# Attention's sums turned, inverted and widened on VectorE in 32x32 blocks instead of through TensorE and ScalarE

## The chip, the cores and the metric

One Trainium2 chip, one of its cores. The metric is the device time of one execution in microseconds (us). The engines named below are TensorE (PE in the profile, its weight loads PEld), VectorE (DVE), ScalarE (ACT), GpSimd (POOL) and SyncE (SP, which issues DMAs).

## The reference

Two layers of a transformer-like block run over 4 pictures of 16x16 tokens with 192 channels (1024 tokens). The first layer has a mixture of experts in the place of attention (stage A) and a second mixture (stage B); the second layer has attention (stage C) and a third mixture (stage D). The change lies in stage C. Cut to what matters there:

```python
attn = jnp.einsum('bqd,bkd->bqk', q * scale, k)              # 4 pictures x 12 heads, 256 queries x 256 keys
attn = (attn.reshape(B * nh, H, W, H, W) + rel_h[:, :, :, :, None] + rel_w[:, :, :, None, :]).reshape(B * nh, HW, HW)
probs = jax.nn.softmax(attn, axis=-1)
out = probs @ v                                              # a head has 16 channels
out = out.reshape(B, nh, H, W, hd).transpose(0, 2, 3, 1, 4).reshape(B, H, W, C)
x = x + out @ proj_w + proj_b
```

After that each token is normalised over its channels and goes to two of eight experts (stage D).

## The kernel before

The program is written by hand for each engine: every engine has its own list of instructions, they run in that order, and semaphores (`wait_ge`, `then_inc`) hold them to one another. There is no scheduler; the order in the code is the order on the engine.

Attention works in 12 steps (`STEPS`), each of four heads of one picture; three steps make a picture. In this text a step has these parts, in the order in which TensorE issues them. Step k is the round k of the loop `for k in range(STEPS)`.

- S0 and S1 (`scores`, line 1059): the raw scores of two heads each, of the *next* step's heads, into the three PSUM banks `s_banks`.
- A0 and A1 (`scores_across`, line 1082): the scores again, of this step's heads, with keys on partitions and each query's maximum already taken off. ScalarE turns each into exponentials (line 738).
- back (`over_back`, line 1113): two transposes that bring the inverted sums of the softmax, widened to 32 columns a head, back into the layout in which they are multiplied.
- V (`values`, line 1097): the exponentials times the values, of the *previous* step. Four heads stand at partitions 0, 32, 64 and 96 of the bank `o_bank`, each with 16 channels and in the 17th row the sum of its exponentials, for 256 queries in the columns.
- sums (`sums_across`, line 1106): two transposes of a copy of that result, so that the sums come to lie in columns.
- M (`maxima_across`, line 1069): four transposes of the next step's maxima, into `tail_bank`.
- project (`project`, line 1120): once per picture, the 12 matmul instructions that multiply the normalised heads by the projection, in steps 6 and 9 and twice behind the loop.

On VectorE a step has max0 to max3 (`maxima`, line 1477: the negated maximum of one head, each as soon as its scores are there), less (`less_max`, line 1483: maxima onto the queries, which A0 of the next step waits for), recip (`over_sums`, line 1488: one divided by the sums, 8 numbers per partition), norm (`normalise`, line 1494: heads times inverted sums) and, once per picture, add (`add`, line 1499: the projection onto `x`). The normalisation of stage D's tokens (`norm_group`, lines 1224 to 1229, and `scale_group`, line 1218) is spread over the last steps.

The sums of one step go through four engines: ScalarE copies V's result out of PSUM (`outputs`, line 746), TensorE turns it (sums), VectorE inverts, GpSimd widens each inverted sum to 32 columns (line 625), TensorE turns it back (back), VectorE multiplies (norm). The waits that keep buffers apart are on counters: V waits for ScalarE's copy of the step before (`c_o`) and for recip (`c_over`), M waits for norm (`c_norm`), since `tail_bank` holds back's result too, and in a step with project V waits for add (`c_added`), since project writes into `o_bank`.

Behind the loop the front of stage D begins: `turn` transposes one of the eight tiles of tokens (line 766), ScalarE copies it (line 655), `gate_logits` multiplies it by the gate (lines 785 and 786). The last two tiles wait for the last picture's add and norm. `keep_warm` (line 774) multiplies a constant matrix only to keep TensorE busy.

## Time and profile before

| what | us |
|---|---|
| three runs | 513.07, 512.41, 513.16; median 513.07 |
| the profiled execution's own time | 512.57 |
| its span in the trace | 511.0 |
| TensorE busy in the span | 483.7 (95%) |
| VectorE busy | 290.5 (57%) |
| ScalarE busy | 169.4 (33%) |
| GpSimd busy | 186.5 (36%) |
| attention's steps, from S0 of step 0 to A0 of step 11 | 278.06 to 349.49 |
| end of attention and front of stage D, to the last two turns | 349.49 to 370.18 |

The span is what lies between the first and the last instruction of the trace; the execution's own time is 1.57 us longer than that. Times in the trace count from the span's start. A matmul instruction of fp32 operands shows as two records, so that "x8" in a row for S0 are its four matmul instructions. A row that merges several instructions gives the start of the first and the length to the end of the last; matmuls overlap, so that the length is a little more than the distance to the next row.

### The profile page before, as it was taken

What the parts mean: (1) busy time and instruction counts of PE and PEld (TensorE: products, weight loads), DVE (VectorE), ACT (ScalarE), POOL (GpSimd) and SP (SyncE); (2) the same over time, 40 slices, a digit from 0 to 9 for tenths busy, and PEclk for the clock granted to TensorE, in tenths of its full rate; (3) what the DMA queues carried; (4) which work ended last, traced back from release to release, by engine and by line L of the source; (5) the groups of instructions that cost most, each with busy time, mean ns of one, the idle gap of its engine ahead of it and who ended that gap; (6) DMA issues with size and microseconds to landing.
All of it is one profiled execution on the core that took longest, in us unless ns stands there. A gap on an engine that the chain in (4) does not pass through costs nothing.

```text
span 511.0 us, 18558 instructions
## 1 busy us (share of the span) xinstructions
PE 483.7 (95%) x7664; PEld 415.7 (81%) x7664; DVE 290.5 (57%) x758; ACT 169.4 (33%) x288; POOL 186.5 (36%) x306
## 2 busy tenths in 40 slices
PE   6999999999998999999999999997979999999995
PEld 5547899999987999999477667664869999999994
DVE  5463467676467656535434656653476556565644
ACT  2313143434020334335530443333103343434420
POOL 4523167675223455422700000111115355555420
PEclk9999999999999999999999999998998999999999
DMA  8999921212393111103154799910101111111116
GB/s 246 252 265 259 306 80 49 64 51 58 108 342 119 35 42 42 42 19 113 44 173 114 202 259 251 238 54 1 63 31 34 35 41 38 47 36 44 32 33 185
DMA packets 48005, 56.82 MB, mean 111 GB/s; under 512 B 5292, under 2 KB 39726, under 8 KB 47921
## 3 DMA queue, kind: packets, MB, share of 16 engines
q1 hardware_dynamic: 41700, 44.54, 32.3%
q0 software_dynamic: 4992, 10.23, 7.3%
q8 instruction: 62, 1.02, 0.9%
q10 hardware_dynamic: 1232, 0.89, 0.7%
q14 instruction: 19, 0.16, 0.1%
HBM read 42.66 MB, written 12.98 MB: 109 GB/s over the span
## 4 chain that ended last, share of the span: by engine, by line
PE 82%; DVE 8%; DMA 6%; issue 2%; SPq 1%; ACT 1%; POOL 0%; ACTq 0%; DVEq 0%; POOLq 0%
PE bank L857 25%; PE bank L872 16%; PE bank L1059 4%; PE bank L1082 4%; PE bank L774 3%; PE bank L916 3%; PE bank L918 3%; PE bank L1097 3%; PE bank L989 2%; PE bank L833 2%; PE bank L836 2%; PE bank L952 2%; DMA gather<-y_rows 2%; PE bank L1120 2%; DMA x<-in_x 1%
## 5 line engine op out<-in xcount | busy, mean ns | idle before, releaser
L857 PE MATMUL bank<-xt,arena 128*64 128x64 f32 (+1 forms) x3712 | 122.4, 221 | 1.1 <-DVE xt L1344 1.1
L857 PEld LDWEIGHTS bank<-xt,arena 128*64 128x64 f32 (+1 forms) x3712 | 120.8, 137 | 3.1 <-DVE xt L1344 1.5
L556 POOL DMA_INDIRECT y_rows<-gather,store_row x52 | 58.4, 1123 | 85.1 <-DVE gather L1365 80.4
L661 ACT ACTIVATE hidt<-bank 128x384 f32<-128x384 f32 (+1 forms) x104 | 46.7, 449 | 128.8 <-PE bank L857 124.7
L544 POOL DMA_INDIRECT gather<-x_rows,fetch_row x52 | 55.7, 1071 | 46.8 <-POOL fetch_row L541 31.1
L874 PE MATMUL bank<-arena,hidt 128*64 128x192 f32 x384 | 72.4, 327 | 0.0
L872 PE MATMUL bank<-w,hidt 128*64 x384 | 72.4, 326 | 0.0
L1339 DVE COPY arena<-w 128x768 f32 (+1 forms) x128 | 63.7, 557 | 13.8 <-issue 9.6
L774 PE MATMUL bank<-ident 128*128 128x128 f32 x528 | 67.2, 287 | 4.0 <-POOL token_at L514 4.0
L774 PEld LDWEIGHTS bank<-ident 128*128 128x128 f32 x528 | 63.9, 200 | 4.8 <-POOL token_at L514 4.0
L1365 DVE TENSOR_TENSOR gather<-bank,w_bias 64x192 f32<-64x192 f32 x64 | 22.7, 355 | 58.9 <-PE bank L874 58.5
L872 PEld LDWEIGHTS bank<-w,hidt 128*64 128x64 f32 x384 | 47.8, 137 | 5.1
L672 ACT ACTIVATE arena<-w 128x1152 f32 x32 | 37.2, 1164 | 36.3 <-DVE expert_of L1310 20.1
L874 PEld LDWEIGHTS bank<-arena,hidt 128*64 128x64 f32 x384 | 47.8, 137 | 0.0
L738 ACT ACTIVATE arena<-bank 128x512 f32<-128x512 f32 x48 | 26.0, 595 | 44.5 <-PE bank L1082 44.5
L1477 DVE TENSOR_REDUCE arena<-bank 128x2 f32<-128x512 f32 x48 | 30.9, 687 | 13.2 <-PE bank L1059 13.2
L874 PE MATMUL bank<-xn,hidt 128*64 128x192 f32 x160 | 32.3, 326 | 0.0
L872 PE MATMUL bank<-arena,hidt 128*64 x160 | 32.3, 326 | 0.0
L625 POOL COPY arena<-arena 128x256 f32<-128x256 f32 x12 | 4.9, 406 | 74.3 <-DVE arena L1488 74.3
L1059 PE MATMUL bank<-arena 48*128 48x256 f32 x192 | 27.2, 403 | 2.0 <-DVE arena L1477 2.0
L1082 PE MATMUL bank<-arena 49*128 49x256 f32 x192 | 25.0, 378 | 1.6 <-DVE arena L1483 0.8
L1344 DVE COPY xt<-bank 128x256 f32<-128x256 f32 x52 | 22.0, 424 | 7.3 <-PE bank L836 6.7
(187 smaller groups left out, 792.5 us busy)
## 6 DMA issues: line engine op xcount, KB each, us to landing
w<-in_w_b SPq DMA_DIRECT2D x8, 576.0 KB
w<-in_w_d SPq DMA_DIRECT2D x8, 576.0 KB
x_rows<-xn SPq DMA_DIRECT2D x20, 192.0 KB, 3.4
arena<-in_fc SPq DMA_DIRECT2D x8, 384.0 KB
w<-in_w_b SPq DMA_DIRECT2D x8, 384.0 KB
w<-in_w_d SPq DMA_DIRECT2D x8, 384.0 KB
xn<-y_rows SPq DMA_DIRECT2D x12, 192.0 KB, 3.4
q_rows<-w SPq DMA_DIRECT2D x3, 768.0 KB, 4.3
```

Source lines behind the costliest of these rows:

```text
L544: pool.indirect_dma_start(out=xs[u], out_offset=None, in_=x_rows, in_offset=bass.IndirectOffsetOnAxis(fetch_row[u][:, :], 0)).then_inc(til ...
L556: pool.indirect_dma_start(out=y_rows, out_offset=bass.IndirectOffsetOnAxis(store_row[u][:, :], 0), in_=y[u], in_offset=None).then_inc(stor ...
L661: act.activation(hidt[u][:, n * per:(n + 1) * per, :], h_ps[u][n][:, 0:per * P].rearrange("p (k t) -> p k t", t=P), ACT.Gelu).then_inc(s.h ...
L672: act.activation(s.tile_out[j % 2], s.w_out[:, ds(e, 1), :, :].rearrange("p o k c -> p (o k) c"), ACT.Copy).then_inc(tile_out_in, 1)
L774: pe.matmul(scratch[:, 0:P], ident[:, :], ident[:, :], start=True, stop=True)
L857: last = pe.matmul(h_ps[u][n][g * SEG:(g + 1) * SEG, k * P + half * SEG:k * P + (half + 1) * SEG], s.tile_w[u][half][0:rows, c, f:f + SEG] ...
L872: pe.matmul(y_banks[u][0:SEG, 0:C], hidt[u][:, k, 0:SEG], s.w_out[:, ds(e, 1), k, :], start=(k == 0), stop=(k == s.chunks - 1))
L874: last = pe.matmul(y_banks[u][SEG:P, 0:C], hidt[u][:, k, SEG:P], s.tile_out[u][:, k, :], start=(k == 0), stop=(k == s.chunks - 1))
L1059: last = pe.matmul(s_banks[(first + h) % 3][:, n * HW:(n + 1) * HW], q_ring[s % RING][rows, p, n * P:(n + 1) * P], k_ring[s % RING][rows, ...
L1082: last = pe.matmul(t_banks[(first + h) % 3][:, k * HW:(k + 1) * HW], k_ring[s % RING][rows, p, k * P:(k + 1) * P], q_less[s % 2][rows, p, ...
L1339: dve.tensor_copy(s.tile_w[u][half][0:rows, c, :], s.w_in[0:rows, c, ds(e, 1), :].rearrange("p o f -> p (o f)"))
L1477: dve.tensor_reduce(neg_max[s % 2][:, i // 2, :, 64 * (i % 2) + 3 * HD], s_banks[h % 3].rearrange("p (n k) -> p n k", n=QT), AX.X, ALU.max ...
```

## The change

The copy on ScalarE, both pairs of transposes on TensorE and the widening on GpSimd go. VectorE reads V's result straight from PSUM, three times:

- turn (`turn_sums`): a transpose of the 128x256 result in blocks of 32x32. Within each block rows become columns, so the 17th row, which held the sums of 32 queries, becomes the 17th column, with one query on each of 32 partitions.
- recip (`over_sums`): one divided by that column of each of the eight blocks, from SBUF.
- widen: each inverted sum, repeated 32 times by an access pattern with step zero, transposed in blocks again, so that it stands in 32 rows of a head under its own query's column.
- norm: V's result in PSUM times that.

Since norm now reads V's bank itself, V waits for norm of the step before (`c_norm`). The last step's V writes into another bank (`s_banks[2]`). project writes into `tail_bank` and stands in steps 4, 7 and 10 and once behind the loop; there M waits for add. VectorE's new pieces stand between the maxima, and `norm_group` and `scale_group` stand ahead of less in steps 6, 9 and 7, 10.

```diff
+        def values_at(s):
+
+            return (s_banks[2] if s == STEPS - 1 else o_bank)[:, 0:HW]
 
         def out_bank(b):
 
-            return t_banks[1] if b >= BATCH - 2 else o_bank
+            return tail_bank
...
-                pool.wait_ge(c_over, s + 1)
-                pool.tensor_copy(over_wide[s % 2].rearrange("p n (j r) -> p n j r", r=32),
-                                 over_sum[s % 2].rearrange("p n (j o) -> p n j o", o=1).broadcast_to([P, QT, HEADS_A_STEP, 32])).then_inc(c_wide, 1)
...
-            def outputs(s):
...
-                act.activation(o_sums[:, s % 3, :], o_bank[:, 0:HW], ACT.Copy).then_inc(c_o, 1)
...
-                if s >= 1:
-                    pe.wait_ge(c_o, s)
-                if s >= 2:
-                    pe.wait_ge(c_over, s - 1)
+                if 1 <= s < STEPS - 1:
+                    pe.wait_ge(c_norm, s)
                 for k in range(QT):
                     for j in range(4):
-                        last = pe.matmul(o_bank[32 * j:32 * j + 32, 0:HW],
+                        last = pe.matmul(values_at(s)[32 * j:32 * j + 32, :],
...
-            def sums_across(s):
...
-            def over_back(s):
...
-                if k >= 6 and k % 3 == 0:
-                    project(k // 3 - 2)
-                if k >= 3:
-                    over_back(k - 3)
-                if k >= 6 and k % 3 == 0:
-                    pe.wait_ge(c_added, k // 3 - 1)
+                if k >= 4 and k % 3 == 1:
+                    project(k // 3 - 1)
                 if k >= 1:
                     values(k - 1)
-                if k >= 2:
-                    sums_across(k - 2)
+                if k >= 4 and k % 3 == 1:
+                    pe.wait_ge(c_added, k // 3)
                 if k + 1 < STEPS:
-                    if k >= 3:
-                        pe.wait_ge(c_norm, k - 2)
                     maxima_across(k + 1)
 
-            over_back(STEPS - 3)
             values(STEPS - 1)
-            sums_across(STEPS - 2)
-            project(BATCH - 2)
             pe.wait_ge(D.gate_in, 32)
             turn(D, 0)
             turn(D, 1)
             gate_logits(D, 0)
-            pe.wait_ge(c_norm, STEPS - 2)
-            over_back(STEPS - 2)
-            sums_across(STEPS - 1)
             turn(D, 2)
             gate_logits(D, 1)
-            keep_warm(2, bank[1])
-            over_back(STEPS - 1)
+            project(BATCH - 1)
             turn(D, 3)
             gate_logits(D, 2)
-            pe.wait_ge(c_added, BATCH - 1)
-            project(BATCH - 1)
             gate_logits(D, 3)
...
+            def turn_sums(s):
+                dve.wait_ge(c_o_ps, s + 1)
+                dve.transpose(sums_turned[s % 2], values_at(s)).then_inc(c_turned, 1)
+
             def over_sums(s):
-                dve.wait_ge(c_sum_ps, s + 1)
-                dve.wait_ge(c_o, min(s + 2, STEPS))
-                dve.reciprocal(over_sum[s % 2], sums_at(s).rearrange("p (n j r) -> p n j r", n=QT, r=32)[:, :, :, HD]).then_inc(c_over, 1)
+                dve.wait_ge(c_turned, s + 1)
+                dve.reciprocal(over_sum[s % 2], sums_turned[s % 2].rearrange("p (b r) -> p b r", r=32)[:, :, HD]).then_inc(c_over, 1)
+
+            def widen(s):
+                dve.wait_ge(c_over, s + 1)
+                dve.transpose(over_wide[s % 2].rearrange("p (b r) -> p b r", r=32),
+                              over_sum[s % 2].rearrange("p (b o) -> p b o", o=1).broadcast_to([P, HW // 32, 32])).then_inc(c_wide, 1)
 
             def normalise(s):
-                dve.wait_ge(c_over_ps, s + 1)
+                dve.wait_ge(c_wide, s + 1)
                 if s >= 3:
                     dve.wait_ge(c_out_ps, s // 3)
-                dve.tensor_tensor(o_all[:, s % 3, :], o_sums[:, s % 3, :], over_bank(s)[:, 0:HW], ALU.mult).then_inc(c_norm, 1)
+                dve.tensor_tensor(o_all[:, s % 3, :], values_at(s), over_wide[s % 2], ALU.mult).then_inc(c_norm, 1)
...
-            normalise(STEPS - 3)
-            over_sums(STEPS - 2)
-            add(BATCH - 2)
-            normalise(STEPS - 2)
-            over_sums(STEPS - 1)
             dve.wait_ge(c_added, BATCH - 1)
             norm_group(D, BATCH - 2)
+            turn_sums(STEPS - 2)
+            turn_sums(STEPS - 1)
+            over_sums(STEPS - 2)
+            over_sums(STEPS - 1)
+            widen(STEPS - 2)
+            widen(STEPS - 1)
+            normalise(STEPS - 2)
             normalise(STEPS - 1)
             scale_group(D, BATCH - 2)
             add(BATCH - 1)
```

Three places show how instructions move. A row is one instruction, or several that are alike: line, operation, output and inputs, shape, and the semaphores waited for; lines of the changed kernel have other numbers than those of the kernel before. First TensorE in step 3, from A1 to M, before (1082 is A1, 1113 back, 1097 V, 1106 sums, 1069 M):

```order
L1082 MATMUL bank<-arena 128x256 [waits attn_exp,attn_less]
L1082 MATMUL bank<-arena 128x256 x3
L1113 MATMUL bank<-ident,arena 128x128 [waits attn_wide]
L1113 MATMUL bank<-ident,arena 128x128
L1097 MATMUL bank<-arena 32x256 [waits attn_o,attn_over,attn_v_pad,attn_exp]
L1097 MATMUL bank<-arena 32x256 x7
L1106 MATMUL bank<-ident,arena 128x128 [waits attn_o]
L1106 MATMUL bank<-ident,arena 128x128
L1069 MATMUL bank<-ident,arena 128x128 [waits attn_max,attn_norm]
L1069 MATMUL bank<-ident,arena 128x128 x3
```

The same place now (1064 is A1, 1077 V, 1051 M):

```order
L1064 MATMUL bank<-arena 128x256 [waits attn_exp,attn_less]
L1064 MATMUL bank<-arena 128x256 x3
L1077 MATMUL bank<-arena 32x256 [waits attn_norm,attn_v_pad,attn_exp]
L1077 MATMUL bank<-arena 32x256 x7
L1051 MATMUL bank<-ident,arena 128x128 [waits attn_max]
L1051 MATMUL bank<-ident,arena 128x128 x3
```

Four transposes are gone from each step, and the wait for norm has moved from M to V. Second VectorE in the same step, before (1477 are max0 to max3, 1494 norm, 1483 less, 1488 recip):

```order
L1477 TENSOR_REDUCE arena<-bank 128x2 [waits attn_max_ps,attn_s_ps]
L1477 TENSOR_REDUCE arena<-bank 128x2 [waits attn_s_ps] x3
L1494 TENSOR_TENSOR arena<-arena,bank 128x256 [waits attn_over_ps]
L1483 TENSOR_TENSOR arena<-arena,bank 128x512 [waits attn_max_ps]
L1488 RECIPROCAL arena<-bank 128x8 [waits attn_o,attn_sum_ps]
```

VectorE in the same step now (1438 is turn, 1428 a maximum, 1442 recip, 1446 widen, 1453 norm, 1434 less):

```order
L1438 STREAM_TRANSPOSE arena<-bank 128x256 [waits attn_o_ps]
L1428 TENSOR_REDUCE arena<-bank 128x2 [waits attn_max_ps,attn_s_ps]
L1442 RECIPROCAL arena<-arena 128x8 [waits attn_turned]
L1428 TENSOR_REDUCE arena<-bank 128x2 [waits attn_s_ps]
L1446 STREAM_TRANSPOSE arena<-arena 128x256 [waits attn_over]
L1428 TENSOR_REDUCE arena<-bank 128x2 [waits attn_s_ps]
L1453 TENSOR_TENSOR arena<-bank,arena 128x256 [waits attn_wide]
L1428 TENSOR_REDUCE arena<-bank 128x2 [waits attn_s_ps]
L1434 TENSOR_TENSOR arena<-arena,bank 128x512 [waits attn_max_ps]
```

turn stands ahead of max0 and norm between the third and the fourth maximum. Third TensorE around the last picture's project, behind the loop, before (774 is `keep_warm`, 1113 back of step 11, 766 the turn of tile 3, 785 and 786 the gate logits of tile 2, 1120 project):

```order
L774 MATMUL bank<-ident 128x128 x2
L1113 MATMUL bank<-ident,arena 128x128 [waits attn_wide]
L1113 MATMUL bank<-ident,arena 128x128
L766 MATMUL bank<-ident,xn 96x128 [waits D_xt,D_xn]
L766 MATMUL bank<-ident,xn 96x128
L785 MATMUL bank<-gated,xt 128x8 [waits D_xt]
L786 MATMUL bank<-gated,xt 128x8
L1120 MATMUL bank<-arena 128x192 [waits attn_norm,attn_added]
L1120 MATMUL bank<-arena 128x192 x5
```

And now (748 is a turn, of tile 2 and then of tile 3, 767 and 768 the gate logits, of tile 1 and then of tile 2, 1086 project):

```order
L748 MATMUL bank<-ident,xn 96x128 [waits D_xt,D_xn]
L748 MATMUL bank<-ident,xn 96x128
L767 MATMUL bank<-gated,xt 128x8 [waits D_xt]
L768 MATMUL bank<-gated,xt 128x8
L1086 MATMUL bank<-arena 128x192 [waits attn_norm]
L1086 MATMUL bank<-arena 128x192 x5
L748 MATMUL bank<-ident,xn 96x128 [waits D_xt,D_xn]
L748 MATMUL bank<-ident,xn 96x128
L767 MATMUL bank<-gated,xt 128x8 [waits D_xt]
L768 MATMUL bank<-gated,xt 128x8
```

The turn of tile 3 and the gate logits of tile 2, which stood ahead of this project, stand behind it.

## Rows read from the trace of the kernel before

**Rows 1.** The page: span, and each engine's busy time, share and instructions.

```profile
span 511.0 us, 18558 instructions
PE 483.7 (95%) x7664; PEld 415.7 (81%) x7664; DVE 290.5 (57%) x758; ACT 169.4 (33%) x288; POOL 186.5 (36%) x306
```

**Rows 2.** Stretches (steps 1, 4, 6, 8; tail): length, busy times, TensorE clock, DMA.

```profile
283.54:288.97 5.43, 5.43 (x54) 3.64 (x53) 3.27 (x5) 2.52 (x6) 0.00 (x0) 1.00 0.79 228
...
300.63:306.65 6.02, 6.02 (x57) 4.06 (x57) 3.76 (x7) 2.57 (x6) 0.85 (x2) 1.00 1.10 258
...
312.67:321.18 8.51, 8.08 (x70) 6.04 (x69) 4.27 (x8) 2.55 (x6) 0.40 (x1) 1.00 1.10 253
...
327.20:333.84 6.64, 6.10 (x58) 4.11 (x57) 4.57 (x12) 2.55 (x6) 1.11 (x2) 1.00 0.85 212
...
352.40:357.00 4.60, 3.27 (x23) 1.18 (x21) 1.19 (x4) 1.47 (x3) 0.43 (x1) 0.63 0.00 0
```

**Rows 3.** Timeline of TensorE, end of step 4: start, length, line, operands, idle before.

```profile
304.48 0.44 PE L1113 MATMUL bank<-ident,arena 128*128 128x128 f32 x2
...
306.12 0.60 PE L1069 MATMUL bank<-ident,arena 128*128 128x128 f32 x4
```

**Rows 4.** Timeline of VectorE in step 4.

```profile
301.80 1.29 DVE L1477 TENSOR_REDUCE arena<-bank 128x2 f32<-128x512 f32 x2 [0.25 <-PE bank L1059]
303.71 1.29 DVE L1477 TENSOR_REDUCE arena<-bank 128x2 f32<-128x512 f32 x2 [0.62 <-PE bank L1059]
...
306.76 0.69 DVE L1483 TENSOR_TENSOR arena<-arena,bank 128x512 f32<-128x512 f32 x1 [1.39 <-PE bank L1069]
307.36 0.20 DVE L1488 RECIPROCAL arena<-bank 128x8 f32<-128x8 f32 x1
```

**Rows 5.** VectorE's instructions by line and shape: count, busy us, mean ns, idle before.

```profile
L1477 DVE TENSOR_REDUCE arena<-bank 128x2 f32<-128x512 f32 x48 | 30.9, 687 | 13.2 <-PE bank L1059 13.2
...
L1494 DVE TENSOR_TENSOR arena<-arena,bank 128x256 f32<-128x256 f32 x12 | 5.0, 420 | 7.2 <-PE bank L1120 3.8 <-PE bank L1113 3.3
...
L1463 DVE COPY w<-bank 96x256 f32<-96x256 f32 x4 | 1.9, 579 | 1.9 <-PE bank L1010 1.9
```

**Rows 6.** Timeline of step 6, around project.

```profile
316.51 2.22 PE L1120 MATMUL bank<-arena 128*128 128x192 f32 x12
...
318.56 0.38 PE L1113 MATMUL bank<-ident,arena 128*128 128x128 f32 x2
318.76 0.55 DVE L1499 TENSOR_TENSOR x<-x,bank 128x384 f32<-128x384 f32 x1 [1.73 <-PE bank L1120]
...
319.37 1.07 PE L1097 MATMUL bank<-arena 128*32 128x256 f32 x16 [0.43 <-DVE x L1499]
...
320.90 0.38 ACT L746 ACTIVATE arena<-bank 128x256 f32<-128x256 f32 x1 [3.20 <-PE bank L1097]
```

**Rows 7.** Timeline from the last less to the front of stage D.

```profile
348.75 0.69 DVE L1483 TENSOR_TENSOR arena<-arena,bank 128x512 f32<-128x512 f32 x1 [1.39 <-PE bank L1069]
...
349.49 1.14 PE L1082 MATMUL bank<-arena 49*128 49x256 f32 x8 [0.78 <-DVE arena L1483]
...
351.39 1.17 PE L1082 MATMUL bank<-arena 49*128 49x256 f32 x8 [0.77 <-ACT arena L738]
...
352.53 1.09 ACT L738 ACTIVATE arena<-bank 128x512 f32<-128x512 f32 x2 [0.79 <-PE bank L1082]
...
353.11 1.93 PE L1097 MATMUL bank<-arena 128*32 128x256 f32 x16
...
364.58 2.19 PE L1120 MATMUL bank<-arena 128*128 128x192 f32 x12
...
366.97 0.62 PE L766 MATMUL bank<-ident,xn 128*96 128x128 f32 x4
...
367.84 0.39 PE L785 MATMUL bank<-gated,xt 96*128 96x8 f32 x2 [0.25 <-ACT xt L655]
...
370.18 0.60 PE L766 MATMUL bank<-ident,xn 128*96 128x128 f32 x4
```

More of the change, by code:

```diff
@@ L201, in build @@
         probst = [carve(arena, P, QT, HW) for _ in range(HEADS)]
-        o_sums, o_all = (carve(arena, P, HEADS // 4, HW) for _ in range(2))
-        over_sum = [carve(arena, P, QT, HEADS_A_STEP) for _ in range(2)]
-        over_wide = [carve(arena, P, QT, P) for _ in range(2)]
+        o_all = carve(arena, P, HEADS // 4, HW)
+        sums_turned, over_wide = ([carve(arena, P, HW) for _ in range(2)] for _ in range(2))
+        over_sum = [carve(arena, P, HW // 32) for _ in range(2)]
         taken[arena.tensor.name] = tile_w_from
@@ L291, in build @@
         (c_xt_ps, c_xt, c_q_ps, c_q, c_k_ps, c_k, c_relh_ps, c_relh, c_relw_ps, c_relw, c_v_ps, c_v, c_spilled,
-         c_v_pad, c_s_ps, c_max, c_max_ps, c_less, c_t_ps, c_exp, c_o_ps, c_o, c_sum_ps, c_over, c_wide, c_over_ps, c_norm, c_out_ps, c_added) = (
+         c_v_pad, c_s_ps, c_max, c_max_ps, c_less, c_t_ps, c_exp, c_o_ps, c_turned, c_over, c_wide, c_norm, c_out_ps, c_added) = (
             sem(f"attn_{n}") for n in (
                 "xt_ps", "xt", "q_ps", "q", "k_ps", "k", "relh_ps", "relh", "relw_ps", "relw", "v_ps", "v", "spilled",
-                "v_pad", "s_ps", "max", "max_ps", "less", "t_ps", "exp", "o_ps", "o", "sum_ps", "over", "wide", "over_ps", "norm", "out_ps", "added"))
+                "v_pad", "s_ps", "max", "max_ps", "less", "t_ps", "exp", "o_ps", "turned", "over", "wide", "norm", "out_ps", "added"))
         c_spilled_late, c_q_by_column = sem("attn_spilled_late"), sem("attn_q_by_column")
@@ L738, in exps @@
                     act.activation(probst[h % HEADS], t_banks[h % 3].rearrange("p (k q) -> p k q", k=QT), ACT.Exp).then_inc(c_exp, 1)
-            def outputs(s):
-                act.wait_ge(c_o_ps, s + 1)
-                if s >= 1:
-                    act.wait_ge(c_sum_ps, s)
-                if s >= 3:
-                    act.wait_ge(c_norm, s - 2)
-                act.activation(o_sums[:, s % 3, :], o_bank[:, 0:HW], ACT.Copy).then_inc(c_o, 1)
-            for k in range(STEPS + 1):
-                if k < STEPS:
-                    exps(k)
-                if k >= 1:
-                    outputs(k - 1)
+            for k in range(STEPS):
+                exps(k)
             front(D)
@@ L1100, in values @@
                 last.then_inc(c_o_ps, 1)
-            def sums_across(s):
-                pe.wait_ge(c_o, s + 1)
-                for n in range(QT):
-                    last = pe.transpose(sums_at(s)[:, n * P:(n + 1) * P], o_sums[:, s % 3, n * P:(n + 1) * P], ident[:, :])
-                last.then_inc(c_sum_ps, 1)
-            def over_back(s):
-                pe.wait_ge(c_wide, s + 1)
-                for n in range(QT):
-                    last = pe.transpose(over_bank(s)[:, n * P:(n + 1) * P], over_wide[s % 2][:, n, :], ident[:, :])
-                last.then_inc(c_over_ps, 1)
             def project(b):
@@ L1507, in _ @@
             for k in range(STEPS):
+                if k >= 2:
+                    turn_sums(k - 2)
                 if k + 1 < STEPS:
-                    for i in range(HEADS_A_STEP):
-                        maxima(k + 1, i)
-                if k >= 6 and k % 3 == 0:
-                    add(k // 3 - 2)
-                if k >= 3:
-                    normalise(k - 3)
+                    maxima(k + 1, 0)
+                if k >= 2:
+                    over_sums(k - 2)
+                if k + 1 < STEPS:
+                    maxima(k + 1, 1)
+                if k >= 2:
+                    widen(k - 2)
+                if k + 1 < STEPS:
+                    maxima(k + 1, 2)
+                if k >= 2:
+                    normalise(k - 2)
+                if k + 1 < STEPS:
+                    maxima(k + 1, 3)
+                if k in (6, 9):
+                    dve.wait_ge(c_added, k // 3 - 1)
+                    norm_group(D, k // 3 - 2)
+                if k in (7, 10):
+                    scale_group(D, k // 3 - 2)
+                if k >= 4 and k % 3 == 1:
+                    add(k // 3 - 1)
                 if k + 1 < STEPS:
                     less_max(k + 1)
-                if k >= 2:
-                    over_sums(k - 2)
-                if k in (7, 10):
-                    dve.wait_ge(c_added, k // 3 - 1)
-                    norm_group(D, k // 3 - 2)
-                elif k in (8, 11):
-                    scale_group(D, k // 3 - 2)
-            normalise(STEPS - 3)
-            over_sums(STEPS - 2)
-            add(BATCH - 2)
-            normalise(STEPS - 2)
-            over_sums(STEPS - 1)
             dve.wait_ge(c_added, BATCH - 1)
             norm_group(D, BATCH - 2)
+            turn_sums(STEPS - 2)
[5 more added lines that the diff above has]
+            normalise(STEPS - 2)
             normalise(STEPS - 1)
```

5 lines of the change are left out of this document (removed).

## The prediction

> **What bounds the kernel now.** I read the page first, then the stretches step by step, then the timelines of TensorE and VectorE. The page shows TensorE busy for 483.7 of 511.0 us and VectorE for 290.5 [rows 1]: the reader is to see that only TensorE's list is nearly full. The stretches show that this holds inside attention. A plain step lasts 6.02 us and TensorE is busy for all of it, while VectorE has 3.76 us of work [rows 2]. The timelines then show what else lies close to the end of a step. S1 of step 4 begins where max0 has just ended: max0 starts 1.17 us into the step (301.80 less 300.63) and takes 0.69 [rows 4, 5], which with 0.06 to wake TensorE (add ends at 319.31, V starts at 319.37 [rows 6]) is 1.92. So VectorE, though half idle, has one place where any lateness reaches TensorE. Behind the loop it is different: from A0 of step 11 at 349.49 to the last turns at 370.18 [rows 7] TensorE waits for ScalarE, VectorE and GpSimd in turn, 0.78 and 0.77 us in the first two waits, and the clock falls to a mean of 0.63 of full [rows 2].
>
> **The loop: what goes.** A plain step loses back and sums. What is left can be read off the kernel before: step 1 has neither yet, has V and M, and lasts 5.43 us, all of it busy [rows 2]. So at TensorE's own pace a step falls from 6.02 to 5.43.
>
> **The loop: the new wait.** V now waits for norm, and norm stands behind max2. In step 4 max2 starts at 303.71, which is 3.08 into the step [rows 4]. Two maxima take 1.29 and one 0.69 [rows 4, 5], so an instruction that need not wait starts 0.60 behind a maximum, and I reckon starts as length less 0.08. norm starts at 3.68, takes 0.42 [rows 5], wakes V after 0.06: 4.16. A1 ends, and V could start, at 3.85 (304.48 less 300.63 [rows 3]). V waits 0.31 us that it did not wait before. Behind it on TensorE stand M and the next S0, on which less and max0 hang, so the whole step moves: 5.74, not 5.43.
>
> **The loop: turn and widen.** No VectorE transpose is in this trace. Let d be the length of one. Below, nothing that moves 256 columns through VectorE from PSUM costs less than the multiply's 0.42 [rows 5]; nearest above is the copy that writes its 256 columns in another order, 0.58 [rows 5]; farthest is eight blocks, each at the pace of a short instruction, recip's 0.20 [rows 4] less 0.08: 8 x 0.12 + 0.08 = 1.04. [...]
>
> turn has room. less starts 0.11 into a step (306.76 less 306.65, which is 300.63 plus 6.02) and frees VectorE 0.60 later [rows 4]: turn at 0.71, max0 free to start at 0.71 + d - 0.08, needed at 1.17. Up to d = 0.54 turn costs nothing, hidden under S0. widen (start 2.49) has the time until max2 at 3.08, and is hidden up to d = 0.67; recip falls between the two with 0.12. If that cover is gone, each 0.1 us more delays max0, S1 and all behind it by 0.1, above 0.67 by 0.2. VectorE's work grows to 3.76 + 0.84 = 4.60 of 5.74, so it does not become the bound. ScalarE's and GpSimd's lost work was not late in the loop and gives nothing there. norm_group now stands ahead of less in steps 6 and 9: VectorE is free at 4.62 (norm 0.34, max3 0.60 behind 3.68), less is due at 5.85, and norm_group is some 0.8 (4.57 less 3.76 in step 8 [rows 2]): hidden, and the step where it delayed a maximum, 6.64 against 6.02, becomes a plain one.
>
> **The loop: project.** It takes 2.05 (316.51 to 318.56 [rows 6]) and now stands in steps 4, 7 and 10, behind the wait for norm: V starts at 4.16 + 2.05 = 6.21. M has to wait for add, which starts 2.25 behind project's start and takes 0.55 [rows 6]: 4.16 + 2.86 = 7.02 with waking, while M comes 1.05 behind V (5.43 less 3.85 less M's 0.53 [rows 2, 3]), at 7.26. Hidden; before, V waited 0.43 for it [rows 6].
>
> **The loop's sum**, from step 2 (288.97, the end of step 1) to A0 of step 11. Before: 349.49 - 288.97 = 60.52. After: six plain steps, 6 x 5.74 = 34.44; steps 4 and 7, 2 x 7.79 = 15.58; step 10 to A0, M at 7.26, less 0.64 behind M (306.76 less 306.12 [rows 3, 4]), A0 0.74 behind less [rows 7]: 8.64. Together 58.66. Gain 1.9, though one more project lies in it. A0 of step 11 falls at 347.6.
>
> **Behind the loop.** There the way of the sums was the path: twice V, sums, recip, GpSimd, back, norm, and a project between, from 349.49 to the last project at 364.58 [rows 7], 15.1 us. Now: A1 starts 1.90 after A0 (it waits for an exponential) and the last two exponentials end 2.23 after A1 (352.53 + 1.09 less 351.39 [rows 7]), so the last V starts at 347.63 + 1.90 + 2.23 + 0.06 = 351.82. A reader sees V's result 1.53 after its start (319.37 to 320.90 [rows 6]): 353.35. Then on VectorE start to start: turn 0.34, recip twice 0.12, widen twice 0.34, norm 0.34 and the second norm in full, 0.42: 2.02, and 0.06 to TensorE: 355.43. The three turns and two gate logits ahead of project lie beside this. [...] Two V now stand there; one at the lower level is +0.9, both are twice that, none is nothing. I take one: project at 356.3. From project to the last turns it was 370.18 - 364.58 = 5.60; now the turn of tile 3 stands behind project, and its logits come 0.87 after it (366.97 to 367.84 [rows 7]), a piece that was not there: 6.47. Last turns at 362.8 instead of 370.18. Everything behind them (routing, experts) is unchanged.
>
> **Sum.** 7.4 us earlier, 1.9 in the loop and 5.5 behind it. The profiled execution took 512.57, its span 511.0; 512.57 - 7.4 = 505.2. The median of the runs stands 0.50 above that execution: 505.7. By the bounds: d at 0.58 makes nine steps 0.04 longer and the chain behind the loop (a turn, two widens) 0.48: gain 6.5, 506.6. Clock at full or both V at the lower level: 504.8 or 506.6. The forecast's own range is 504.3 to 507.5.
>
> **Rivals.**
> (a) The clock falls behind the loop for longer: TensorE now also stands idle just ahead of the last project. If both V (0.9 each) and project (2.05) run at the lower level, 3.0 us go beyond what I took: gain 4.4 at least, with the turns some 4; 509. For it: the 0.63 [rows 2]. Against it: the project at 364.58 took 2.19, as the one in the loop did [rows 6, 7]. [...] Step 6, with 8.08 busy of 8.51, kept 1.00 [rows 2]. [...]
> (b) Slower: the transposes cost what eight short instructions do. Above d = 0.67 the step is 4.53 + 2d (turn pushes max0, widen pushes max2, norm pushes V); at d = 1.04 it is 6.61, longer than before. Nine steps lose 7.8 and the chain behind the loop 1.9 against my forecast: 2.3 slower, 515.4. It decides from d = 0.93, where 9 x (2d - 1.21) + 3 x (d - 0.42) = 7.4. For it: no row shows a transpose here. Against it: every row of 256 columns lies at 0.42 to 0.58 [rows 5].
> (c) V does not wait for norm, because maxima come sooner once TensorE's list is shorter. Then steps are 5.43 and the gain grows by 9 x 0.31 = 2.8: 502.9. Against it: max2 hangs on S1, which keeps its place in the step.
> (d) The gain is given back because stage D waits for something that does not come earlier, its weights: no change, 513. For it: their loads fill the DMA engines in step 4 (share 1.10). Against it: the share is 0.00 from 352.40 on [rows 2], so they have landed; and the loads of later steps' scores, in the same queue, left no idle time in step 4.
>
> **Chances.** Forecast 66%, (a) 14%, (b) 8%, (c) 7%, (d) 5%. A measurement of this kernel tells 0.2%, some 1 us, from no change. Faster: forecast, (a), (c), 0.87. Within: (d), 0.05. Slower: (b), 0.08. The range 502.6 to 509.2 takes in (c) and (a) and leaves out (b) and (d).
>
> **What would show it.** Right: turn and widen near 0.42; plain steps near 5.74 with V the only piece that waits, for norm; A0 of step 11 near 347.6, the last project near 356, the last turns near 363. Wrong: a transpose over 0.54 with S1 waiting for max0; steps at 5.43; a clock below 1 inside the loop or around the last project; idle time ahead of stage D's first tiles that was not there.

## The result: 507.93 us, and what the profile after it shows

| | before | changed |
|---|---|---|
| median of the runs made together (range) | 512.74 (512.39 to 513.16, 4 runs) | 507.93 (507.56 to 508.84, 4 runs) |
| ratio, with its 95% interval | | 0.9908 [0.9891, 0.9926] |
| the profiled execution's own time, its span | 512.57, 511.0 | 507.56, 506.0 |

The change makes the kernel 4.8 us faster; 7.4 were forecast, and the median lies 0.4 above the forecast's own range of 504.3 to 507.5. The two profiled executions differ by 5.0 in their spans. Cut where the work changes, they give:

| stretch | before | changed | gain |
|---|---|---|---|
| start to the end of step 1 | 288.97 | 288.00 | 0.97 |
| step 2 to A0 of step 11 | 60.52 | 59.51 | 1.01 |
| A0 of step 11 to the last turns | 20.69 | 13.93 | 6.76 |
| last turns to the end of the last expert matmul | 124.14 | 124.31 | -0.17 |
| from there to the last mixture (mix: each token's weighted sum of its expert results, TensorE's last work) | 9.24 | 10.13 | -0.89 |
| mix and the last stores | 7.44 | 10.12 | -2.68 |

Two of these lines are what the change was to bring. The last two, 3.6 us lost in code that the change does not touch, lie where the prediction had everything unchanged. The page of the changed kernel, as in [rows 1]:

```profile
span 506.0 us, 18414 instructions
PE 479.2 (95%) x7612; PEld 413.3 (82%) x7612; DVE 298.9 (59%) x782; ACT 164.9 (33%) x276; POOL 180.8 (36%) x294
```

TensorE lost 52 matmul records and as many weight loads, 104 instructions; this number returns below. The stretches of the changed kernel's steps 1 and 3 and of step 4 with its project, and 10 us behind the loop, beside [rows 2] (length, busy times of PE, PEld, DVE, ACT, POOL, clock, DMA):

```profile
282.57:288.00 5.43, 5.43 (x54) 3.63 (x53) 3.27 (x5) 2.19 (x5) 0.00 (x0) 1.00 0.76 235
293.83:299.67 5.84, 5.51 (x54) 3.71 (x53) 4.38 (x9) 2.17 (x4) 0.44 (x1) 1.00 1.09 251
299.67:307.56 7.89, 7.65 (x66) 5.55 (x66) 4.94 (x10) 2.17 (x4) 0.07 (x1) 1.00 1.09 237
346.00:356.00 10.00, 8.00 (x77) 5.36 (x74) 6.06 (x20) 3.20 (x7) 0.69 (x1) 1.00 0.02 8
```

A plain step is 5.84 instead of 6.02, and TensorE, which had no free time in it, now has 0.33. The clock is 1.00 in the loop and, in this execution, behind it too. VectorE in step 3 of the changed kernel (start, length, line, operands; L1434 is less, L1438 turn, L1428 a maximum, L1442 recip, L1446 widen, L1453 norm):

```profile
293.94 0.69 DVE L1434 TENSOR_TENSOR arena<-arena,bank 128x512 f32<-128x512 f32 x1 [1.24 <-PE bank L1051]
294.54 0.44 DVE L1438 STREAM_TRANSPOSE arena<-bank 128x256 f32<-128x256 f32 x1
295.00 0.69 DVE L1428 TENSOR_REDUCE arena<-bank 128x2 f32<-128x512 f32 x1
295.61 0.19 DVE L1442 RECIPROCAL arena<-arena 128x8 f32<-128x8 f32 x1
...
296.91 0.69 DVE L1428 TENSOR_REDUCE arena<-bank 128x2 f32<-128x512 f32 x1 [0.20 <-PE bank L1041]
297.52 0.41 DVE L1453 TENSOR_TENSOR arena<-bank,arena 128x256 f32<-128x256 f32 x1
```

TensorE in the same step (L1064 is A1, L1077 V, L1051 M), and the head of the project in the next:

```profile
296.71 1.03 PE L1064 MATMUL bank<-arena 49*128 49x256 f32 x8
298.08 1.07 PE L1077 MATMUL bank<-arena 128*32 128x256 f32 x16 [0.33 <-DVE arena L1453]
299.08 0.66 PE L1051 MATMUL bank<-ident,arena 128*128 128x128 f32 x4
...
303.82 2.22 PE L1086 MATMUL bank<-arena 128*128 128x192 f32 x12 [0.24 <-DVE arena L1453]
```

The reader is to see the one idle time in a step, ahead of V, ended by norm. max0 still starts 1.17 into the step, as in [rows 4]: turn lies hidden under S0. Behind the loop, TensorE of the changed kernel, beside [rows 7]:

```profile
347.51 1.14 PE L1064 MATMUL bank<-arena 49*128 49x256 f32 x8 [0.78 <-DVE arena L1434]
349.42 1.14 PE L1064 MATMUL bank<-arena 49*128 49x256 f32 x8 [0.77 <-ACT arena L731]
350.48 2.28 PE L1077 MATMUL bank<-arena 128*32 128x256 f32 x32
...
354.86 2.22 PE L1086 MATMUL bank<-arena 128*128 128x192 f32 x12
...
361.44 0.60 PE L748 MATMUL bank<-ident,xn 128*96 128x128 f32 x4
```

The end is where the gain is given back. The chain of work that ended last, before (start, length, what):

```profile
495.97 2.35 DMA y_rows<-gather,store_row
...
499.82 3.60 DMA gather<-y_rows
503.42 0.14 issue
503.56 4.23 PE bank L966 x24
```

and in the changed kernel:

```profile
487.40 3.40 DMA y_rows<-gather,store_row
...
492.30 3.45 DMA gather<-y_rows
495.75 0.14 issue
495.88 6.90 PE bank L948 x24
```

The last store of expert results takes 3.40 instead of 2.35 until the loads behind it may start, and the 24 matmul records of mix take 6.90 instead of 4.23. The stretch of mix shows why, as a row of the same columns as in [rows 2], first before:

```profile
503.56:507.78 4.22, 4.22 (x24) 3.81 (x24) 1.11 (x2) 0.00 (x0) 0.00 (x0) 1.00 0.64 209
```

and then in the changed kernel:

```profile
495.88:502.77 6.89, 6.88 (x24) 6.59 (x24) 1.11 (x2) 0.00 (x0) 0.00 (x0) 0.59 0.42 136
```

The granted clock is 1.00 before and 0.59 after: 0.50 from 495.88 to 501.38, the half or lower clock of this text, and 1.00, the full one, from 501.90 on. TensorE stood idle for 2.79 us ahead of mix before, 3.69 after.

### The profile page after: what moved, and what is told of

The parts are those of the page before. It is cut to its first block, busy times and chain, and to the rows that moved or that the text cites. A ratio compares the mean times of both kernels' runs of the same rounds, so it can differ in the third digit from the quotient of the medians.

```text
span 506.0 us, 18414 instructions
## 1 busy us (share of the span) xinstructions
PE 479.2 (95%) x7612; PEld 413.3 (82%) x7612; DVE 298.9 (59%) x782; ACT 164.9 (33%) x276; POOL 180.8 (36%) x294
## 3 DMA queue, kind: packets, MB, share of 16 engines
q8 instruction: 62, 1.02, 0.8%
## 4 chain that ended last, share of the span: by engine, by line
PE 81%; DVE 8%; DMA 4%; issue 3%; POOL 1%; ACT 1%; SPq 1%; POOLq 0%; DVEq 0%
PE bank L839 25%; PE bank L854 17%; PE bank L1041 5%; PE bank L756 4%; PE bank L898 3%; PE bank L900 3%; PE bank L971 2%; PE bank L1064 2%; PE bank L1077 2%; PE bank L815 2%; PE bank L818 2%; PE bank L934 2%; PE bank L948 2%; PE bank L1086 2%; DMA y_rows<-gather,store_row 2%
## 5 line engine op out<-in xcount | busy, mean ns | idle before, releaser
L552 POOL DMA_INDIRECT y_rows<-gather,store_row x52 | 57.5, 1106 | 85.6 <-DVE gather L1316 81.1
L1428 DVE TENSOR_REDUCE arena<-bank 128x2 f32<-128x512 f32 x48 | 32.1, 680 | 7.6 <-PE bank L1041 7.5
L610 POOL COPY arena<-gather 128x384 f32<-128x384 f32 x4 | 2.0, 504 | 81.4 <-PE bank L1077 57.1
L517 POOL TENSOR_TENSOR rstd<-var_eps,minus_half 128x2 f32<-128x2 f32 x16 | 11.9, 745 | 45.7 <-DVE var_eps L1180 45.5
```

The costliest lines, as they stand in the source:

```text
L552: pool.indirect_dma_start(out=y_rows, out_offset=bass.IndirectOffsetOnAxis(store_row[u][:, :], 0), in_=y[u], in_offset=None).then_inc(stor ...
L1428: dve.tensor_reduce(neg_max[s % 2][:, i // 2, :, 64 * (i % 2) + 3 * HD], s_banks[h % 3].rearrange("p (n k) -> p n k", n=QT), AX.X, ALU.max ...
```

## The experiments

My theory after these traces: the loop's gain is smaller because V wakes 0.15 us behind norm, and the rest of the miss is at the end, where the clock falls in a longer idle gap. The rivals: the half clock at the end is an accident of one execution; VectorE and not the wait for norm sets the step.

**The changed kernel again, unedited.**

> The changed kernel once more, nothing edited. Theory: the changed kernel gains 7.8 us by the last turns of stage D's front and gives 3.7 us back at the very end, 2.7 of them because the last mixing (the matmuls that sum two experts' rows per token) runs at the lower of TensorE's two clock levels, and 1.0 because the last rows land later. If that is lawful and no accident of one execution, this run again ends near 507.9, again with a granted clock near 0.5 in its last 5 us. Rival (an accident of one profiled execution): the clock at the end is 1.0 here and the median falls near 505.

Measured: 507.39 us, ratio 0.9911 [0.9882, 0.9941] to the kernel before in the same rounds. Steps of 5.83, mix after a gap of 3.95 us and again at the lower clock (0.59 over mix). The loss at the end is no accident of one execution. Some runs may go without it: the two fastest of the twelve, 504.55 and 505.38, show a mean granted clock of 1.00 and 0.997 over the whole run, the other ten 0.982 to 0.993.

**The filler longer.** TensorE runs filler matmuls behind the experts, to stay busy until mix.

```diff
-            keep_warm(28)
+            keep_warm(40)
```

> The changed kernel with 40 instead of 28 constant multiplies ahead of the last mixing, 2.8 us more of them, which lie in TensorE's wait of 3.7 us for the last rows. Clock theory: the mixing runs at the full level, as before the change, and the time falls by 2.7 to about 505.2. Rival (the end is late because the rows land late, the clock does not matter): the mixing's pace changes nothing that counts, 507.9. Second rival (the longer keeping warm delays the mixing): 508 to 509.

Measured: 506.14 us, ratio 0.9891 [0.9843, 0.9939]. The gap fell to 1.75 us, mix ran at full clock (1.00), its matmuls 0.33 apart instead of 0.64. From the last turns to the end of the trace it took 141.2 us instead of 144.6, but not all of these 3.3 us are the filler's. Mix and the last stores took 7.4 instead of 10.1 and began 0.75 later behind the experts (10.88 instead of 10.13), which together makes 2.0. The other 1.4 lie in the routing and the experts, 122.94 instead of 124.31, where the clock was 1.00 throughout; in the first execution of the changed kernel it had fallen there for a while:

```profile
375.00:379.00 4.00, 4.00 (x23) 4.00 (x23) 2.99 (x11) 1.90 (x2) 1.65 (x3) 0.57 0.09 25
```

About as much, 1.3, was lost behind the loop, where this time the clock fell to 0.50 (352.00 to 355.25; A0 of step 11 to the last turns 15.23 instead of 13.93). The median is 1.3 below that of the changed kernel in the same rounds, where 2.7 were expected.

**norm ahead of max2.** The same work; norm is issued one place earlier on VectorE.

```diff
-                if k + 1 < STEPS:
-                    maxima(k + 1, 2)
                 if k >= 2:
                     normalise(k - 2)
+                if k + 1 < STEPS:
+                    maxima(k + 1, 2)
```

> The changed kernel with norm ahead of max2 instead of behind it. Theory: in nine steps V waits 0.40 us for norm and nothing else holds the step, so that a step falls from 5.83 to 5.43 and the time by 9 x 0.40 = 3.6, to 504.3, if the end keeps its clock level. Rival (VectorE's maxima take over): norm now pushes max2 and max3, M waits for max3, and of the 0.40 some 0.2 to 0.4 comes back in each step: 506 to 508.

Measured: 504.32 us, ratio 0.9845 [0.979, 0.99]. TensorE in this kernel, two V in a row:

```profile
291.43 1.07 PE L1077 MATMUL bank<-arena 128*32 128x256 f32 x16
...
296.86 1.07 PE L1077 MATMUL bank<-arena 128*32 128x256 f32 x16
```

No idle time ahead of V, and a step of 5.43: the pace that the prediction read off step 1 before the change. The wait for norm was the whole of what a step held above it. From S0 of step 0 to A0 of step 11 it is 73.36 us instead of 76.72.

**Both.** norm ahead of max2 and the longer filler.

> Both edits together: norm ahead of max2, and 40 instead of 28 constant multiplies ahead of the last mixing. If the wait for norm (3.6) and the clock at the end (2.7) are separate and both real, they add: 507.9 - 6.3 = 501.6. If what is won in the loop is given back behind it, whatever the amount, this ends where the run with the longer keeping warm alone ends, near 505.

Measured: 501.53 us (500.46 to 504.86, 6 runs), ratio 0.9815 [0.9766, 0.9865]: faster than both kernels. Loop as in the last one, gap 1.60, mix at full clock (1.00).

**The same filler in the kernel before.**

> The kernel before with the last run of filler matmuls lengthened from 28 to 40. My theory, that the filler only matters where the last tiles' weighted sums (mix) would otherwise be met at the lower clock: before, the clock is already 1.00 through the last 15 us and mix starts 2.79 us after the filler ends, so the longer filler only fills idle time: no change, within 0.5 us of the kernel before. Rival: the longer filler helps by itself, whatever the clock (or the 1.3 to 2.9 us won with it in the changed kernel was something else than the clock): 1.5 to 2.5 us faster here too.

Measured: 510.82 us against 511.75, ratio 0.9985 [0.9959, 1.0011]. No change that can be told, with mix at full clock as it was (1.00 in both): the filler is not worth anything in itself.

**A shorter filler in the kernel before**, 18 instead of 28.

> The kernel before with the last run of filler matmuls shortened from 28 to 18, so that TensorE stands idle ahead of mix for some 5 us instead of 2.79, longer than the 3.69 to 3.95 in the changed kernel. My theory (the idle stretch ahead of mix decides at which clock level mix runs): mix at 0.50, its pairs 0.64 instead of 0.33 apart, 2.7 us slower than the kernel before. Rival (the clock at the end depends on what the tokens' tail of attention did, not on this gap): clock 1.00 through mix, no change.

Measured: 512.74 us, ratio 1.0027 [0.9997, 1.0056]; the time alone does not decide. The trace does. The gap and mix in this kernel:

```profile
495.13:500.30 5.17, 0.00 (x1) 0.04 (x1) 3.34 (x14) 0.00 (x0) 0.00 (x0) 0.90 0.75 220
500.30:507.27 6.97, 6.97 (x24) 6.67 (x24) 1.11 (x2) 0.00 (x0) 0.00 (x0) 0.59 0.37 119
```

With a gap of 5.17 the kernel before has the slow mix of the changed one, 6.97 us and 0.59. So this loss goes with the idle gap, in both kernels. That the time rose by only some 1.0 of the 2.7 is not explained in full; in one of three further executions of the kernel before (below) mix began at the lower clock too.

**turn twice.** A second turn in each step, behind the first.

```diff
                 dve.transpose(sums_turned[s % 2], values_at(s)).then_inc(c_turned, 1)
+                dve.wait_ge(c_turned, 2 * s + 1)
+                dve.transpose(sums_turned[s % 2], values_at(s)).then_inc(c_turned, 1)
...
-                dve.wait_ge(c_turned, s + 1)
+                dve.wait_ge(c_turned, 2 * s + 2)
```

> The changed kernel with turn issued twice in each step, the second after the first. It adds one turn of 0.44 us to VectorE between less and max0. My theory, that turn has only about 0.10 us of slack before max0 makes S1 late: a step grows from 5.83 by some 0.35 to 0.40, S1 waits for max0, and the time is 10 x 0.37 + 0.6 behind the loop = 4.3 us longer than the changed kernel, near 511.7. Rival (VectorE has 1.2 us free in a step, so that a second turn is hidden): steps stay at 5.83, only the 0.5 to 0.9 us behind the loop shows, near 508.3.

Measured: 513.23 us, ratio 1.0033 [0.9998, 1.0068], some 5.5 above the changed kernel by the profiled executions (513.11 less 507.56), where 4.3 were expected. VectorE in one step, the two turns and max0:

```profile
300.69 0.44 DVE L1438 STREAM_TRANSPOSE arena<-bank 128x256 f32<-128x256 f32 x1
301.17 0.45 DVE L1440 STREAM_TRANSPOSE arena<-bank 128x256 f32<-128x256 f32 x1
301.54 0.65 DVE L1428 TENSOR_REDUCE arena<-bank 128x2 f32<-128x512 f32 x1
```

and S1 on TensorE, which now waits for it:

```profile
302.25 1.13 PE L1041 MATMUL bank<-arena 48*128 48x256 f32 x8 [0.27 <-DVE arena L1428]
```

max0 starts 0.39 later in its step and the step grows from 5.83 to 6.19. VectorE was busy for 4.38 us of 5.84, and a further 0.45 could not be hidden: its room lies elsewhere in the step. From S0 of step 0 to A0 of step 11 that makes 3.25; of the rest, 1.3 is the lower clock behind the loop again (0.50 from 352.50 to 355.80; 15.71 from A0 to the last turns) and some 0.5 the second turns there. Behind mix this execution is 1.0 longer than that of the changed kernel, which the run does not explain, and attention starts 0.4 earlier.

**Where the longer gap comes from: further executions.** In the changed kernel the filler was as long as before; the gap grew because the last store landed later. Three executions of the kernel before and one of the changed one:

> The kernel before, unedited, profiled again. So far the stretch from the end of the experts (the start of the last run of 28 filler matmuls) to the first mix lasted 5.1 to 7.3 us in three executions of the kernel before and its fillers' variants, and 6.3 to 7.8 in six of the changed kernel and its variants. My theory (the longer idle gap ahead of mix belongs to the changed kernel): about 6.0 again, a gap of under 3 us and mix at full clock. Rival (this stretch is as long as its stores and loads happen to take in an execution, in both kernels): anywhere from 5 to 8, and where it exceeds 7 mix runs at half clock here too.

> The kernel before, unedited, a further execution. Theory and rival as for the one ahead of it: about 6.0 and full clock, or anywhere from 5 to 8 with the clock at half where it exceeds 7.

> The kernel before, unedited, a third further execution. Theory and rival as for the two ahead of it: about 6.0 and full clock, or anywhere from 5 to 8 with the clock at half where it exceeds 7.

> The changed kernel, unedited, a further execution beside the three of the kernel before. Theory: from the end of the experts to mix about 7.0 again, the gap near 3.8 and mix at half clock. Rival (a draw in each execution): anywhere from 5 to 8, and where it is under 6.1 mix runs at full clock.

Measured, one run each: 510.63, 511.81 and 510.57 us for the kernel before, 507.82 for the changed one. The stretches in these expectations were read wrongly: a filler matmul is two records in the trace, and I counted the filler from its middle, so that the "6.0" and "7.0" are 9.2 and 10.1 from the end of the experts, and the spread over the kernels with another filler was not real. Read from the end of the last expert matmul to mix, six executions of the kernel before and its variants gave 9.24, 9.55, 9.39, 9.26, 9.17 and 9.32; seven of the changed kernel and its variants 10.13, 10.40, 10.88, 10.97, 10.72, 10.08 and 11.08. The two do not overlap: the later store belongs to the changed kernel. The gap was 2.82, 2.72 and 2.87 in the three before, 4.63 in the changed one. In two of the three mix ran at full clock (1.00); in the one with 2.72 it began at the lower level (0.50 from 501.45 to 504.30) and took 5.08 us from its first matmul's start to its last's, where 3.7 is full and 6.4 half clock. So the length of the gap alone does not tell the level in every execution.

**What delays the store.** The DMA view of the 5 us behind the experts, GB/s in 40 slices, before:

```profile
GB/s 0 0 0 0 0 0 0 0 0 0 258 332 123 74 0 0 0 0 0 0 0 0 0 0 0 0 442 209 123 13 0 0 0 0 0 0 0 0 0 0
```

and in the changed kernel, with the line of the instruction queue (packets, MB, share of the time of 16 engines):

```profile
GB/s 0 0 0 0 0 0 0 0 0 0 258 332 123 74 0 0 0 0 0 0 0 131 0 0 0 0 442 172 111 12 0 0 37 0 0 0 12 0 0 0
...
q8 instruction: 1, 0.02, 1.6%
```

The last two stores are the two bursts. They begin at the same distance from the experts' end. In the changed kernel there is one transfer more, 131 in slice 22: a block of instructions. Behind it the last store has two stragglers, 37 and 12, where before it was done. The block is a single packet, and 1.6% of 16 engines' 5 us is 1.3 us, so that it lasts from slice 22 into slice 33, in which the first straggler begins. By the packet times in the traces, the store's first late packet starts 0.01 us before the block's packet ends in six of the seven executions of the changed kernel and its variants (489.69 and 489.70 in this one), and 0.07 behind its end in the seventh. So the late packets look as if they had stood behind the block's packet; which DMA engine a packet used is not in the traces, and this last link is argued, not shown. In all six executions of before and its variants the last such transfer ahead of mix began before the experts' end, by 0.9 to 1.8 us; in all seven of the changed kernel and its variants it began behind it, by 2.6 to 3.3. The page of either kernel counts 62 packets in this queue, 1.02 MB, some 0.016 MB each. From one of them to the next in the kernel before, 482.99 to 487.95, TensorE was busy for all of the 4.96 us, with 128 matmuls and 124 weight loads: it lost no time there that the trace shows. From these 252 instructions in 4.96 us an estimate is that 104 fewer on TensorE make a block begin two fifths of that, 2.0 us, later. The traces agree: the two blocks ahead of the last one began 11.3 and 6.4 us before the experts' end in the kernel before and 9.5 and 4.4 before it in the changed one, 1.9 and 2.0 later, with some 5 us from one block to the next. The test was to move it back with 60 instructions that cost nothing, where TensorE stood idle long before:

```diff
-            keep_warm(5, bank[5])
+            keep_warm(7, bank[5])
...
-            keep_warm(14)
+            keep_warm(19)
...
-            keep_warm(12, bank[2])
+            keep_warm(14, bank[2])
...
-            keep_warm(20)
+            keep_warm(26)
```

> The changed kernel with 15 more filler matmuls in four places far ahead of the end, where TensorE stood idle anyway (0.61, 1.43, 0.62 and 1.68 us, waiting for the ranks and the table of the second and the fourth token set); nothing else. Each is two matmuls and two weight loads in the trace, so 60 instructions in all, and TensorE reaches a given place of its code that much later in its count. In all six executions of the kernel before and its variants the last transfer of the instruction queue lies about 2 us ahead of the end of the experts, in all seven of the changed kernel and its variants 2 to 3 us behind it, beside the last store of results, whose last packets then land late: from the end of the experts to mix 9.2 to 9.6 us against 10.1 to 11.1. My theory, that the two go together (the change took 104 instructions from TensorE and moved the instruction transfer onto the store): the transfer falls ahead of the end of the experts, the stretch to mix is 9.2 to 9.6 as before the change, the idle gap 2.8, mix at full clock, and the time 1.2 + 2.7 = 3.9 us shorter than the changed kernel, near 504. Rival (the late store has another cause in the changed kernel): the stretch stays at 10.1 to 11.1, mix at half clock, and the time is that of the changed kernel, near 507.6.

Measured: 503.96 us, ratio 0.985 [0.9798, 0.9902] to the kernel before, which took 512.33 in the same rounds; the changed kernel was not run in these. The chain that ended last in this kernel:

```profile
486.92 2.35 DMA y_rows<-gather,store_row
...
490.77 3.71 DMA gather<-y_rows
494.48 0.14 issue
494.62 4.23 PE bank L948 x24
```

and GB/s in the 5 us behind its experts:

```profile
GB/s 0 0 0 0 0 0 0 0 0 0 258 332 111 86 0 0 0 0 0 0 0 0 0 0 0 0 369 258 135 25 0 0 0 0 0 0 0 0 0 0
```

The instruction transfer now begins 0.6 us ahead of the experts' end, the stragglers are gone, the store takes 2.35 as before the change, the stretch to mix is 9.35, the gap 2.90, and mix takes 4.23 at full clock (1.00). The two blocks ahead of the last one lie 1.2 and 1.3 us earlier than in the changed kernel. Both losses at the end come back with one shift of the code: 3.4 of the 3.9 us between the two spans. The rest is the start; this execution had the fall of the clock behind the loop (0.50 from 349.40 to 352.70; 15.22) and not the one in the routing (122.94), which cancel. This shift together with the early norm was not run.

## Why the prediction was right in its direction and wrong in its sum

By its own steps, against the profiled execution (505.2 forecast, 507.56 measured: 2.36 more).

- **TensorE's own pace, 5.43:** held, shown by the kernel with the early norm.
- **turn and widen, d = 0.42:** 0.444 and 0.430 on average (lines of VectorE in the changed kernel, as in [rows 5], with norm for comparison). The nearest row, the multiply's 0.42, was the right one, though not the least (the copy at line 1458 of the kernel before, 96x256 out of PSUM, took 0.414). That a transpose takes the multiply's 0.42, as the sum has it, was the author's estimate; no row of the kernel before has a transpose on VectorE. Rival (b), transposes at 0.93 or more, falls with these lengths.

```profile
L1438 DVE STREAM_TRANSPOSE arena<-bank 128x256 f32<-128x256 f32 x12 | 5.3, 444 | 2.4 <-PE bank L1077 2.4
L1446 DVE STREAM_TRANSPOSE arena<-arena 128x256 f32<-128x256 f32 x12 | 5.1, 430 | 0.0
L1453 DVE TENSOR_TENSOR arena<-bank,arena 128x256 f32<-128x256 f32 x12 | 4.9, 411 | 0.0
```

- **turn's room:** hidden, as reckoned, with about 0.10 to spare; of the 0.48 that a second turn takes, 0.36 showed in the step.
- **The wait for norm: the mechanism held, the size did not.** norm starts 3.69 into the step (3.68 forecast) and ends at 4.10. Then V was to wake after 0.06, taken from add waking V [rows 6]; it starts 0.15 behind norm's end (298.08 less 297.93), in the plain steps throughout. The project waiting for the same norm starts 0.06 behind. So a step is 5.835 and not 5.74. In the project's steps the wake is right (4.15 into the step, forecast 4.16) and V comes 2.15 behind project where 2.05 was taken: 7.89, not 7.79. Nine steps at 0.09 to 0.10: the loop gains 1.01, not 1.9. That is 0.85 of the miss. The trace shows where the later wake comes from. The first row below is a wait instruction of TensorE's own (line 1074, in `values`; ns, shortest, median and longest), the others are the first weight loads of V and of project:

```profile
L1074 PEldq EVENT_SEMAPHORE  x10: 51/51/51, 292.1 to 349.4; - x10
...
298.05 0.18 PEld L1077 LDWEIGHTS bank<-arena 128*32 128x32 f32 x8 [0.71 <-issue]
...
303.82 0.19 PEld L1086 LDWEIGHTS bank<-arena 128*128 128x128 f32 x1 [0.64 <-DVE arena L1453]
```

V waits for three semaphores, and its waits for norm and for the padded values stand in that instruction, which runs from 297.97 to 298.02, ahead of the weight load at 298.05 and V at 298.08. Project has its one wait, for norm, on its first weight load. The V behind add in the kernel before, from which the 0.06 was taken, had its wait for add on the weight load too. A V with norm as its only wait was not run.
- **Rival (c), no wait:** not what this kernel does, but what it does with norm one place earlier. Its price, 2.8 by the prediction, is 3.4 in the trace: six plain steps at 0.40 and three with project at 0.32.
- **norm_group, project, add hidden:** held; all plain steps are 5.83 or 5.84.
- **Behind the loop, gain 5.5 forecast, 6.76 here.** Two terms missed. The result of V: 1.53 from V's start was ScalarE's wait [rows 6]; VectorE begins turn 1.14 behind (352.83 less 351.69). And the 0.9 for the clock, which is V's 1.93 less 1.07 [rows 6, 7]: the clock at the V of 1.93 was 0.50 (352.50 to 355.50), and this execution of the changed kernel kept 1.00, with 2.28 for the two V. In others it did not: A0 of step 11 to the last turns took 13.93 or 13.92 in five executions with the changed tail and 15.22 to 15.23 in two. In the kernel before it took 19.28 to 19.30 in four executions at full clock, 20.69 in the one profiled first, with the clock at 0.63 in part [rows 2], and 23.32 in another. Full clock against full clock the gain is 5.4, and one fall of the clock costs 1.3 to 1.4 or more. The forecast's 5.5 lies near that only because the fall in the first execution of the kernel before stood against the 0.9 and the 0.4 that were put in too much. Rival (a), a fall reaching over the last project, was not seen.
- **The start,** 0.97 earlier, was not forecast and is no part of the change: attention's first S0 lay between 270.2 and 272.6 in fourteen executions of both kinds.
- **"Everything behind them (routing, experts) is unchanged": the step that failed.** The instructions were unchanged, their place in the code was not. 0.89 for the late store and 2.68 for mix at the lower clock (-0.17 in the experts) took back 3.74 of the 7.4. Rival (d) had the gain given back at stage D's weights; there was no new wait for these (124.31 us of routing and experts instead of 124.14). It was given back at the other end of that stage, by a transfer that no term of the sum held.

0.85 lost in the loop, 1.26 and 0.97 won, 3.74 lost at the end: the 2.36. What was won is luck: the 0.97 is where attention happened to start, and the 1.26 hangs on the fall of the clock in the one execution of the kernel before.

## What to carry to other kernels

Price a new wait at the waiter's own wake (here 0.15 us where the wait is an instruction of its own, 0.06 where it sits on the first weight load), and look at once whether the instruction it waits for can be issued a place earlier: here that brought a further 3.1 us (507.39 to 504.32), beside the 4.3 of the change in the same rounds. An edit that shortens one engine's list can also move its transfers of instructions (here 104 fewer on TensorE went with transfers 1.9 and 2.0 us later), so compare the instruction queue's transfers around the last store and the last loads, and the idle gaps ahead of short runs of matmuls, before calling the code behind an edit unchanged. Take more than one execution of each kernel where the clock may fall: at three places here it fell in some executions and not in others, for 1.3 us or more each time. A gain that is smaller than its parts is found by cutting both traces at the same places and adding the differences up.

## What the runs showed of the hardware that was not expected

- One transfer of 0.02 MB of instructions between an indirect store's issue and its packets goes with two late packets, the first of which starts within 0.07 us of that transfer's end, and the wait for that store grows from 2.35 to 3.40 us; with the transfer elsewhere it is 2.35 again.
- mix began at half clock (0.50) in six executions, behind gaps of 3.63, 3.69, 3.95, 4.52, 4.63 and 5.17 us without a matmul, and at full clock (1.00) in seven of eight with shorter gaps. It costs 4.2 us at the one level and up to 7.0 at the other, and it went with the filler: in the changed kernel a longer one gave the first, in the kernel before a shorter one the second.
- Instructions on VectorE that do not wait for each other start some 0.08 us before the one ahead has ended (norm at 297.52 for 0.41, the next maximum at 297.85). Two turns of which the second waits for the first start 0.48 apart (300.69 and 301.17), 0.04 behind the end.
- A wait that TensorE carries out as an instruction of its own, 51 ns long, goes with a start of the matmul behind it 0.15 us after VectorE's end; a wait on the weight load itself goes with 0.06.
